# Two-layer graph and mixture kernel: the first attention's beginning reordered, and the second mixture's rows asked for one tile later

### What is the reference?

```python
def _L1_gnn_ref(h, edge, adj_mask, W_q, W_k, W_v, W_e, W_o):     # 8 heads of 16
    q, k, v = heads(h @ W_q.T), heads(h @ W_k.T), heads(h @ W_v.T)
    scores = einsum('bhid,bhjd->bhij', q, k) / sqrt(16) + edge * W_e
    scores = where(adj_mask, scores, -inf)
    return (softmax(scores) @ v) @ W_o.T
x = x + _L1_gnn_ref(layernorm(x), adj, adj, ...)

def mixture(h, router_w, w1, w2, w3):                            # within _L1_ffn_ref
    top2, weights = the two largest of h @ router_w.T, softmaxed
    y = sum over the two experts e of weight * (silu(h @ w1[e].T) * (h @ w3[e].T)) @ w2[e].T
```

### What was edited?

Both halves of k_blocks are cleared by ScalarE (a copy with scale 0) instead of VectorE. For group 0 the keys are projected ahead of the queries, and VectorE instead of GpSimd makes the low part of the input for groups 0 and 1. Group 2 is fetched plainly into fresh, like groups 0 and 1, and added by VectorE. In the second mixture the queue's order pairs the weights of tile n with the rows of tile n+3 instead of n+4.

```diff
--- before.py
+++ after.py
@@ -1253,13 +1253,13 @@
         adj = sb("adj", [128, 2, GB, N])
         masked = sb("masked", [128, 2, GB, N], BF16)
         scores = sb("scores", [128, 2, W])
-        fresh = sb("fresh", [128, 2, 2, GB, D])
+        fresh = sb("fresh", [128, 3, 2, GB, D])
         sg = {n: ctx.enter_context(nc.semaphore(pre + n)) for n in """weights zeroed part hi split input stats pairs squared
             mean_var rstd_step xn xT xc xc_hi xc_lo proj q_hi q_lo k_hi k_lo kb v_out v masked s_out scores top exp pT_out pT_a
             pv inv yn yT_out yT o_out added""".split()}
         ctx.push(clear_behind(nc, sg))
         block = ctx.enter_context(nc.Block())
-        took = [io["soft"]["a0_took0"], io["soft"]["a0_took1"]]
+        took = [io["soft"][f"a0_took{k}"] for k in range(3)]
         first, both = ([io["soft"][f"a0_{n}{par}"] for par in range(2)] for n in ("first", "both"))
         loads = [(proj_raw, io["proj0"]), (w_v, io["w_v0"]), (w_o, io["w_o0"])]
         loads += [(w_edge, io["w_edge"])]
@@ -1412,8 +1412,13 @@
             transpose_in(0)
             t.wait_ge(sg["weights"], 16 * len(loads))
             t.wait_ge(sg["split"], 1)
-            for n in range(NPROJ + 1):
-                front(0, 0, n)
+            t.wait_ge(sg["xc_hi"], 1)
+            t.wait_ge(sg["xc_lo"], 1)
+            mm3(t, p_front[:, :], proj_hi[:, D:2 * D], proj_lo[:, D:2 * D], xc_hi[:, 0, :], xc_lo[:, 0, :]).then_inc(sg["proj"], 1)
+            t.wait_ge(sg["k_lo"], 1)
+            mm3(t, p_front[:, :], proj_hi[:, 0:D], proj_lo[:, 0:D], xc_hi[:, 0, :], xc_lo[:, 0, :]).then_inc(sg["proj"], 1)
+            t.wait_ge(sg["q_lo"], 1)
+            values(0, 0)
             transpose_in(1)
             over_groups(t, step, 4)
             for j in range(PV_LAG):
@@ -1434,13 +1439,13 @@
             def q_head(g, par):
                 if reached(g, -U - 1, U):
                     a.wait_ge(sg["s_out"], rise(g, -U - 1, U))
-                a.wait_ge(sg["proj"], rise(g, 0, 2))
+                a.wait_ge(sg["proj"], rise(g, 0, 2) if has(g - 1) else 2)
                 a.activation(q_hi[:, par, :], p_front[:, :], ACT.Copy, scale=SCALE).then_inc(sg["q_hi"], 1)
 
             def k_head(g):
                 if has(g - 1):
                     a.wait_ge(sg["kb"], rise(g - 1, KB - 1, KB))
-                a.wait_ge(sg["proj"], rise(g, 1, 2))
+                a.wait_ge(sg["proj"], rise(g, 1, 2) if has(g - 1) else 1)
                 a.activation(k_hi, p_front[:, :], ACT.Copy).then_inc(sg["k_hi"], 1)
 
             def values(g, par):
@@ -1488,12 +1493,12 @@
                     if has(g - 1) and u == ACT_Y:
                         y_in(g - 1)
                     exponent(g, u)
+            for par in range(2):
+                a.activation(k_blocks[:, par, :, :, :, :].rearrange("p s h b n -> p (s h b) n"),
+                             c["ident"][:, :].unsqueeze(1).to_broadcast([128, 2 * H * GB, N]), ACT.Copy, scale=0.0).then_inc(sg["zeroed"], 1)
             evacuate_in(0, 0)
-            for part in (0, 1):
-                if part:
-                    k_head(0)
-                else:
-                    q_head(0, 0)
+            k_head(0)
+            q_head(0, 0)
             values(0, 0)
             evacuate_in(1, 1)
             over_groups(a, step, 4)
@@ -1511,7 +1516,7 @@
                 normalise(v, x_sb, g, mv, rstd[:, 0, :], xn).then_inc(sg["xn"], 1)
 
             def gained(g, par):
-                v.wait_ge(both[par], g * (8 * GB) - (0 if par == 0 else 8 * GB))
+                v.wait_ge(both[par], g * (8 * GB) - (16 * GB if par == 0 else 8 * GB))
 
             def taken(g):
                 xg = x_sb[:, GB * g:GB * g + GB, :]
@@ -1523,6 +1528,11 @@
 
             def front_stats(g, par):
                 layer_norm_stats(v, sg, x_sb, g, stats, mv)
+
+            def low_in(g, par):
+                v.wait_ge(sg["xc"], g + 1)
+                v.wait_ge(sg["xc_hi"], g + 1)
+                v.tensor_tensor(xc_lo[:, par, :], xc[:, par, :], f(xc_hi[:, par, :]), ALU.subtract).then_inc(sg["xc_lo"], 1)
 
             def front_q(g, par):
                 v.wait_ge(sg["q_hi"], g + 1)
@@ -1568,7 +1578,7 @@
 
             def step(g, par):
                 for u in range(U):
-                    if u == 0 and has(g + 2):
+                    if u == 0 and has(g + 2) and not (isinstance(g, int) and g == 0):
                         gained(g + 2, par)
                     unit(g, par, u)
                     if has(g + 1):
@@ -1582,15 +1592,17 @@
                         divide(g - 1, 1)
                     if u == DVE_HALF:
                         divide(g, 0)
+                    if isinstance(g, int) and g == 0 and u == 2:
+                        taken(2)
+                        front_stats(2, 0)
                     if has(g + 2):
-                        if u == 0:
+                        if u == 0 and not (isinstance(g, int) and g == 0):
                             front_stats(g + 2, par)
                         if u == DVE_NORM:
                             front_norm(g + 2)
                     if has(g - 1) and u == DVE_ADD:
                         add_back(g - 1)
             v.memset(v_ones[:, :, :, :, HD:HD + 1], 1.0)
-            v.memset(f(k_blocks[:, 0, :, :, :, :]), 0.0).then_inc(sg["zeroed"], 1)
             v.wait_ge(sg["weights"], 16 * len(loads))
             v.tensor_copy(proj_hi[:, :], proj_raw[:, :]).then_inc(sg["hi"], 1)
             v.wait_ge(sg["hi"], 1)
@@ -1600,12 +1612,13 @@
             taken(0)
             front_stats(0, 0)
             front_norm(0)
-            front_q(0, 0)
+            low_in(0, 0)
             front_k(0)
             taken(1)
+            front_q(0, 0)
             front_stats(1, 1)
             front_norm(1)
-            v.memset(f(k_blocks[:, 1, :, :, :, :]), 0.0).then_inc(sg["zeroed"], 1)
+            low_in(1, 1)
             over_groups(v, step, 4)
             divide(NG - 1, 1)
             add_back(NG - 1)
@@ -1633,7 +1646,7 @@
             def gain(g, k):
                 par = g % 2
                 if k == 1:
-                    p.wait_ge(first[par], 16 * GB * (g // 2))
+                    p.wait_ge(first[par], 16 * GB * (g // 2 - (1 - par)))
                 for b in range(GB):
                     at = (GB * g + b) * 2 + k
                     p.indirect_dma_start(x_sb[:, GB * g + b, :], None, io["results0"], bass.IndirectOffsetOnAxis(ap=c["slot_at"][:, at:at + 1], axis=0), compute_op=ALU.add).then_inc((first, both)[k][par], 16)
@@ -1644,7 +1657,7 @@
                         gain(g + 3, 0)
                     if g + 3 < NG and u == 5:
                         gain(g + 3, 1)
-                    if has(g + 1) and u == 0:
+                    if has(g + 1) and g > 0 and u == 0:
                         split_in(g + 1, 1 - par)
                     if has(g + 2) and u == 3:
                         scales(g + 2)
@@ -1653,10 +1666,9 @@
             take(1, 0)
             scales(0)
             take(1, 1)
-            split_in(0, 0)
-            gain(2, 0)
+            take(2, 0)
             scales(1)
-            gain(2, 1)
+            take(2, 1)
             for g in range(NG):
                 step(g, g % 2)
 
@@ -2398,12 +2410,12 @@
             for n in range(WR):
                 fetch_weights(n)
                 fetch_rows(n + 1)
-            for n in range(WR + 1, XR):
+            for n in range(WR + 1, XR - 1):
                 fetch_rows(n)
             for n in range(WR, NTILE):
                 fetch_weights(n)
-                if n + XR - WR < NTILE:
-                    fetch_rows(n + XR - WR)
+                if n + XR - WR - 1 < NTILE:
+                    fetch_rows(n + XR - WR - 1)
             for g in range(NG):
                 if g == 0:
                     for r in range(YR):
@@ -2666,7 +2678,7 @@
         io["w_dram0"] = nc.dram_tensor("w_dram0", (E * 128, BLOCK0), F32, kind="Internal").ap()
         io["halves1"] = nc.dram_tensor("halves1", (2 * B * N, D), F32, kind="Internal").ap()
         io["w_dram1"] = nc.dram_tensor("w_dram1", (E * 128, 6 * 3 * 128), F32, kind="Internal").ap()
-        io["soft"] = {n: ctx.enter_context(nc.semaphore(n)) for n in """g0_sent0 g0_sent1 a0_first0 a0_first1 a0_both0 a0_both1 a0_took0 a0_took1 f1_sent0 f1_sent1 f1_put0 f1_put1 f1_put2""".split()}
+        io["soft"] = {n: ctx.enter_context(nc.semaphore(n)) for n in """g0_sent0 g0_sent1 a0_first0 a0_first1 a0_both0 a0_both1 a0_took0 a0_took1 a0_took2 f1_sent0 f1_sent1 f1_put0 f1_put1 f1_put2""".split()}
         io["filled"] = ctx.enter_context(nc.semaphore("filled"))
         x_sb = ctx.enter_context(nc.sbuf_tensor("x_sb", [128, B, D], F32))
         seen = ctx.enter_context(nc.sbuf_tensor("seen", [128, 2, E], BF16))
```

### What does the profiler show before the change?

One profiled execution on the slowest core, in us unless ns is written; L12 is line 12 of the kernel. 1 busy time (PEld: TensorE's weight loads), 2 busy tenths in 40 slices (PEclk: granted clock), 3 DMA queues, 4 the chain that ended last, 5 costly groups with the idle time before them and its releaser, 6 DMA issues. The chain is left out here.

```text
span 1826.6 us, 31892 instructions
## 1 busy us (share of the span) xinstructions
PE 1560.0 (85%) x9012; PEld 1288.6 (71%) x9012; DVE 1353.4 (74%) x3672; ACT 979.5 (54%) x2200; POOL 874.2 (48%) x825
## 2 busy tenths in 40 slices
PE   5899999999959991899999995998898459999980
PEld 3677777777747871688888884877787347777760
DVE  3576767676769983888888875798988448777764
ACT  2323232323237870677777773876776336566650
POOL 1135453545333006766666304488787615455560
PEclk9999999999979995899999996998989679999995
DMA  7766464546148872333333211121122146666638
GB/s 211 245 154 152 117 158 110 155 113 160 44 148 266 293 235 57 60 62 61 60 59 59 46 19 33 29 62 53 49 61 56 43 187 212 225 227 226 221 133 276
DMA packets 143960, 234.52 MB, mean 128 GB/s; under 512 B 21142, under 2 KB 78234, under 8 KB 138726
## 3 DMA queue, kind: packets, MB, share of 16 engines
q1 hardware_dynamic: 113878, 198.21, 37.8%
q0 software_dynamic: 29824, 33.87, 7.8%
q10 hardware_dynamic: 144, 1.11, 0.2%
HBM read 126.62 MB, written 91.53 MB: 119 GB/s over the span
## 5 line engine op out<-in xcount | busy, mean ns | idle before, releaser
L2612 POOL DMA_INDIRECT halves<-f_yr,f_xr x156 | 154.0, 987 | 164.3 <-DVE f_yr L2550 126.0
L1458 ACT ACTIVATE a_probs<-a_scores,a_top 128x128 f32<-128x128 f32 x512 | 163.7, 392 | 81.3 <-DVE a_top L1553 79.6
L401 POOL DMA_INDIRECT rows<-g_row,g_slot_i x128 | 129.9, 1015 | 151.4 <-DVE g_slot_i L381 117.1
L1639 POOL DMA_INDIRECT x_sb<-results,slot_at x112 | 174.1, 1554 | 36.6 <-issue 26.3
L1549 DVE SCALAR_TENSOR_TENSOR a_scores<-a_adj,a_w_edge,a_bank 128x128 f32<-128x128 f32 x512 | 143.0, 342 | 33.3 <-PE a_bank L118 33.0
L2289 POOL DMA_INDIRECT rows<-a_row,a_slot_i x128 | 126.0, 984 | 53.4 <-issue 48.3
L1371 PEld LDWEIGHTS a_bank<-a_v_ones,a_probsT 128*128 128x128 f32 x1024 | 124.3, 192 | 0.1
L1371 PE MATMUL a_bank<-a_v_ones,a_probsT 128*128 128x17 f32 x1024 | 123.4, 253 | 0.0
L116 PE MATMUL g_bank<-g_h_hi,g_conv_hi 128*128 128x512 f32 x272 | 120.5, 443 | 0.0
L2539 DVE TENSOR_TENSOR f_work<-f_work,f_bank 128x512 f32<-128x512 f32 x117 | 80.5, 688 | 49.7 <-PE f_bank L118 49.7
L116 PE MATMUL a_bank<-a_k_blocks,a_q_hi 128*128 128x512 f32 x192 | 115.7, 602 | 0.0
(11 more groups left out here) (414 smaller groups left out, 4848.4 us busy)
## 6 DMA issues: line engine op xcount, KB each, us to landing
f_wt<-w_dram SPq DMA_DIRECT2D x39, 1152.0 KB, 7.1
rows<-vacant SPq DMA_DIRECT2D x128, 260.0 KB, 5.6
f_xr<-rows SPq DMA_DIRECT2D x78, 260.0 KB, 3.8
f_wt<-w_dram SPq DMA_DIRECT2D x39, 513.5 KB, 5.0
results<-f_yr SPq DMA_DIRECT2D x39, 256.0 KB, 4.4
w_dram<-g_split SPq DMA_DIRECT2D x32, 288.0 KB, 2.5
a_k_blocks<-a_k_split SPq DMA_DIRECT2D x128, 64.0 KB
a_k_blocks<-a_k_split SPq DMA_DIRECT2D x64, 128.0 KB
```

Source lines behind the costliest of these rows:

```text
L401: p.indirect_dma_start(rows, bass.IndirectOffsetOnAxis(ap=slot_i[:, par, k, b:b + 1], axis=0), row[:, par, b, k, :], None).then_inc(sent[p ...
L1458: i = a.activation(probs[:, u % 2, bass.ts(h, N)], src[:, bass.ts(h, N)], ACT.Exp, bias=top[:, u % 2, h:h + 1])
L1639: p.indirect_dma_start(x_sb[:, GB * g + b, :], None, io["results0"], bass.IndirectOffsetOnAxis(ap=c["slot_at"][:, at:at + 1], axis=0), com ...
L2612: p.indirect_dma_start(halves, bass.IndirectOffsetOnAxis(ap=tile_row(n, b, D + 1, D + 2).bitcast(U32), axis=0), yr[:, n % YR, b, :], None, ...
```

### What were the times without the change?

| | us |
|---|---|
| median of 3 runs | 1837.08 (1836.9 to 1841.56) |
| the profiled execution's own time | 1828.48 |
| its span | 1826.6 |
| TensorE busy | 1560.0 (85%) |
| VectorE busy | 1353.4 (74%) |
| ScalarE busy | 979.5 (54%) |
| GpSimd busy | 874.2 (48%) |
| TensorE's granted clock, mean | 0.915 of full speed |

### What was expected?

One chain without overlap was taken to bound the first attention's start, TensorE nearly all afterwards. About 8 us (clearing, chain ahead, less additions), 1.7 (gather) and 6.5 (second mixture) summed to 16 us: 1821 us, range 1811 to 1830.

### Did it help?

Faster: a run takes 1.4% less time than it did.

| | before | after |
|---|---|---|
| median, us | 1836.99 | 1810.99 |
| lowest and highest | 1835.64 to 1841.56 | 1806.14 to 1816.75 |
| ratio | | 0.9855, 95% interval 0.9822 to 0.9889 |
| span of the profiled execution | 1826.6 | 1814.9 |

The account below looks back on a forecast made before the run.

Parts of the forecast that it names:

- the second mixture's term: Second mixture: one tile less of lead frees weight loads queued behind waiting row loads; about 6.5 us saved of 11.4 us waited.
- The attention's part: First attention: about 8 us from clearing, chain ahead and additions together, plus 1.7 us for the fourth gather.
- The second clearing: First attention, VectorE's second clearing of key blocks: without it VectorE takes up TensorE's ready first scores sooner, 4.9 us saved.
- The held-up gather: First attention, GpSimd's fourth gather, 5.24 us during the first clearing: 4.3 us more saved, at four in ten, counted 1.7 us.
- Keys first and the low part on VectorE: First attention, chain ahead of the scores: low part 2.1 us earlier, keys first 3 us, transposes give back about 1: 4 us.
- The price of the third group's additions: First attention, the third group's two additions on VectorE: they cost 1.4 us, half hidden.
- What is saved at the beginning stays: After the first attention's first scores TensorE is busy nearly all the time, so the time saved before them should stay saved.

### Why was the prediction wrong, point by point?

The prediction gave 1821 us, 16 us less than before, from four terms, with a range of 1811 to 1830 us. 1810.99 us were measured, 26 us less than before. That it would be faster was right. The step that made the number wrong is the second mixture's term: of the 10 us missed it makes 8 (6.5 us forecast, 14.5 measured). The attention's part, 9.7 us forecast and 10.8 measured, came out near in part by luck, since its errors nearly cancelled.

**The main cause.** More than half of the gain is the second mixture. With only the rows asked for one tile later the kernel took 1822.77 us against 1838.29, a ratio of 0.9921, 14.5 us less. With only the first attention's change it took 1828.16 us, a ratio of 0.9941, 10.8 us less. In the old order a weight load stood in SyncE's queue behind a row load that waits for an earlier tile's results to be written, and that chain, 20.3 us long in the trace, did not fit into the time that it had. In the new order TensorE's waits for weights fall from 13 (11.4 us) to one (3.1 us).

**The mixture's term, 6.5 us: the mechanism was right, the size less than half.** The prediction took the 11.4 us that TensorE waited for weights and left out the first wait, put at up to 3.7 us, and a little more. Two things were missing. A wait costs more than its row: TensorE's busy time over nearly the same number of instructions also fell, from 266.21 to 262.20 us. And the one profile of before had a short mixture: in six traces with the old order the tiles took 281.0 to 287.4 us, 283.8 on average, and in two with the new one 268.7 and 269.2 us, a difference of 14.9 us. The prediction never set the chain (weighing of a tile's results, four writes, their landing, row load, weight load: 20.3 us) against the time that has to hold it. Three tiles at 7.1 us are 21.3 us, and the weighing comes 2.3 us behind its tile's first product, so the old order left 19.0 us: less than the chain took. With four tiles there are 26.1 us. The weights' landing alone varied from 5.0 to 9.8 us, so the waits vary from one execution to the next.

**The second clearing, 4.9 us, called the surest term: wrong by itself.** The prediction had VectorE free to take up the scores once the clearing was gone. With the second clearing alone moved to ScalarE, VectorE idled for 7.81 us there for the third group's accumulating gathers, and the first scores came 0.5 us earlier. The wait stands in the program ahead of the first unit; in the profile of before it had no row, because the clearing covered it. In the whole change the 4.9 us were gained, since the third group was also fetched plainly and added two units later: TensorE's first scores are ready at 729.54 us there and VectorE takes them up at 729.67. The prediction booked that part of the change as a cost only.

**The held-up gather, 4.3 us counted at four in ten: it was there in full.** With both clearings on ScalarE GpSimd's fourth gather took 0.99 us instead of 5.24, and the first scores came 4.2 us earlier than with the second clearing alone moved. The argument against it, that gathers beside the second clearing were not held up, was true and did not carry over.

**Keys first and the low part on VectorE, 4 us net: right at the first scores, and worth more behind them.** The forecast was that the copies of keys into their blocks would start 5.1 us earlier and that the second group's transposes would give 1 us back. The copies moved from 33.8 to 24.4 us after the block's first load, 9.4 us, of which 4.3 are the gather and 5.1 this term. The first scores came at 34.8 us, and at 38.6 us in the kernel that lacked this part alone. The two halves of this term, the order and the engine, were not run apart. What the prediction did not see is that the parts need each other. With both clearings moved and the third group plain, but queries first and low parts on GpSimd, the first addition of an attention result to the stream came 4.2 us earlier than before. With the whole of the attention's change except the plain third group it came 2.7 us earlier. With all of it, 12.1 us. Each half alone leaves a wait at another place: in the first case VectorE's second scores waited 3.26 us for TensorE, in the second its first ones waited 5.76 us for the gathers, and TensorE's clock fell back (granted clock 0.69 from 740 to 755 us, against 1.00 with the whole change and 0.89 in the first case).

**The price of the third group's additions, 0.7 us counted of 1.4: between two thirds and all of it was paid.** The first scores came 13.0 us earlier. The first addition came 12.1 us earlier in the trace with the attention's change alone and 11.6 us earlier in that of the whole change, so 0.9 to 1.4 us were lost between them.

**What is saved at the beginning stays: right but for the end.** The shift is the same to 0.1 us from the first to the thirteenth group. With the change, whole or of the attention alone, it falls by 1.3 to 1.8 us by the last, to 10.3 us, and the forecast had nothing for that. This loss, the dearer additions and the gather that was counted at less than half are the errors that nearly cancelled.

### What carries over to other kernels?

An operation that fills the time ahead of a step is worth nothing until the program's other waits at that step are listed: a wait that is covered has no row in the profile, and it appears with its full length as soon as the cover goes. Where one queue asks for two streams in program order, add up the chain that frees the slower stream's buffer and compare it with the time that the tiles in between leave from the chain's start, instead of adding up the waits that one execution happened to show. When the executions of a kernel spread by several microseconds, a term read from one profile is known no better than that.

### What did the runs show of the hardware that was not expected?

A clearing on VectorE can hold up a gather that GpSimd is issuing, but not each one. Beside the first clearing (6.88 us over 8192 columns) the second and third gathers took their usual 0.94 to 0.95 us and the fourth 5.24 us, in three traces with the same number; it ended about 1 us behind the clearing. Beside the second clearing, at 734.12 us of before, the accumulating gathers kept their 1.54 to 1.56 us. With the first clearing on ScalarE the fourth gather took 0.94 to 0.99 us. Why the fourth was hit and the others were not stays open. The Trainium skill, "GPSIMD Engine Reference", section "8. Key points", says that GpSimd shares its SBUF interfaces with VectorE and that they contend when VectorE's instruction runs in a two-port mode or has two SBUF inputs. Here the hold-up came beside a clearing, which has no SBUF input, and other gathers beside a clearing had none. Whether the clearing ran in a two-port mode no trace here shows.

The same clearing on ScalarE, a copy of a constant with scale 0, took 7.0 us for 8192 columns (13.95 us for both halves), where 0.59 us for 512 columns had let the prediction allow 19 us. ScalarE had been idle in that time before, and no engine was seen to wait for the clearing.

TensorE's granted clock fell behind a wait in the first group. With the whole of the attention's change except the plain third group, an idle time of 4.92 us was followed by products of 0.63 us for at least another 11 us, where the kernel without that wait ran them at 0.39 to 0.40 us. The 0.39 us are the higher of the two levels and the 0.63 us the lower.
